# Channel-major output of the scan, and full-height products, in a two-layer kernel on eight cores

**Profile.** The page is one execution under the profiler, slowest core; times in us unless marked ns, Lnnn a source line. Parts: engine busy times, 40 slices in busy tenths (PEclk is TensorE's granted clock), DMA queues, the critical chain, the costliest instruction groups (busy, mean ns, idle before and its releaser), DMA issues. The chain is left out here.

```text
span 456.0 us, 8510 instructions; the slowest of 8 cores (445.4 to 456.0 us)
## 1 busy us (share of the span) xinstructions
PE 421.6 (92%) x3004; PEld 317.7 (70%) x3004; DVE 309.4 (68%) x658; ACT 222.6 (49%) x472; POOL 196.5 (43%) x240
## 2 busy tenths in 40 slices
PE   5899889889999999997989989988899999999996
PEld 2766666667777677775757668756678877787884
DVE  3695677977686877769455664489645776767543
ACT  2256434339355276442393323456334665666653
POOL 7230422852336425443455573443222455445530
PEclk9799999989999999999889999999758999999998
DMA  7920000000000000000000000032101222322100
GB/s 204 303 76 14 0 2 0 2 1 1 0 1 1 1 1 0 1 1 1 0 1 2 0 1 1 1 110 87 36 15 58 70 70 70 106 71 70 36 3 24
DMA packets 7789, 16.50 MB, mean 36 GB/s; under 512 B 1219, under 2 KB 4164, under 8 KB 7620
## 3 DMA queue, kind: packets, MB, share of 16 engines
q1 hardware_dynamic: 7600, 15.93, 11.5%
q10 hardware_dynamic: 148, 0.03, 0.1%
HBM read 15.70 MB, written 0.26 MB: 35 GB/s over the span
## 5 line engine op out<-in xcount | busy, mean ns | idle before, releaser
L209 DVE TENSOR_REDUCE part_max<-psum 128x1 f32<-128x512 f32 (+1 forms) x80 | 49.0, 632 | 25.7 <-PE psum L196 21.1
L1827 ACT ACTIVATE probs<-psum 128x512 f32<-128x512 f32 (+1 forms) x80 | 44.1, 553 | 43.3 <-PE psum L1691 26.0
L552 POOL TENSOR_TENSOR zs<-yv,zs 128x512 f32<-128x512 f32 x16 | 20.7, 1291 | 98.5 <-DVE yv L968 96.1
L1607 POOL TENSOR_TENSOR ex_lo<-ex_raw,ex_hi 128x768 fp32r<-128x768 f32 x22 | 40.7, 1849 | 46.0 <-ACT ex_hi L1799 45.9
L868 DVE SCALAR_TENSOR_TENSOR conv<-pre,small,conv 128x512 f32<-128x512 f32 x60 | 50.9, 906 | 0.2
L539 POOL TENSOR_TENSOR scan<-scan,decay 128x512 f32<-128x512 f32 x16 | 28.1, 1754 | 35.4 <-DVE scan L949 35.4
L103 PE MATMUL psum<-stage 128*128 128x512 f32 (+1 forms) x80 | 35.5, 444 | 3.5 <-DVE stage L850 3.2
L722 ACT ACTIVATE yT<-psum 128x512 f32<-128x512 f32 x16 | 9.5, 595 | 55.0 <-PE psum L1296 55.0
L717 ACT ACTIVATE scan<-psum 128x512 f32<-128x512 f32 x32 | 19.1, 598 | 27.0 <-PE psum L1255 26.9
L104 PE MATMUL psum<-stage 128*128 128x512 f32 (+1 forms) x80 | 32.2, 402 | 0.0
L105 PE MATMUL psum<-stage 128*128 128x512 f32 (+1 forms) x80 | 32.1, 402 | 0.0
(11 more groups left out here) (283 smaller groups left out, 1143.8 us busy)
## 6 DMA issues: line engine op xcount, KB each, us to landing
ex_raw<-in_experts SPq DMA_DIRECT2D x22, 384.0 KB, 3.1
scan<-in_factors SPq DMA_DIRECT2D x1, 2048.0 KB, 16.5
x<-in_u SPq DMA_DIRECT2D x3, 512.0 KB, 18.0
xc<-in_w_xbc SPq DMA_DIRECT2D x1, 640.0 KB, 8.7
zs<-in_w_zdt SPq DMA_DIRECT2D x1, 520.0 KB, 7.0
x<-in_u SPq DMA_DIRECT2D x2, 256.0 KB, 4.2
wo<-in_w_out SPq DMA_DIRECT2D x1, 512.0 KB, 20.1
k_parts<-in_w_own SPq DMA_DIRECT2D x1, 274.0 KB, 6.5
```

What stands on the lines that cost most here:

```text
L209: nc.vector.tensor_reduce(s.part_max[:, p % 2, sp % SPH, first // BANK:first // BANK + 1], s.psum[:, MAX_BANKS[u], 0:w], AX, ALU.max).then ...
L552: nc.gpsimd.tensor_tensor(zs[:, b % 2, j, :], yv[:, c % 2, :], zs[:, b % 2, j, :], ALU.mult).then_inc(y_ready, 1)
L1607: nc.gpsimd.tensor_tensor(w_lo[:, e % WRING, :], w_raw[:, e % RAWS, :], w_hi[:, e % WRING, :].bitcast(F32), ALU.subtract).then_inc(w_lo_re ...
L1827: nc.scalar.activation(probs[:, n % PRING, 0:w], psum[:, B_S + n % 2, 0:w], ACT.Exp, scale=float(DH) ** -0.5).then_inc(prob_ready, 1)
```

**Starting point.**

| | before |
|---|---|
| median of three runs | 454.81 us |
| the profiled execution, its time / its slowest core's span | 457.81 / 456.0 us |
| mean granted TensorE clock of that core | 0.955 |
| busy: TensorE, VectorE, ScalarE, GpSimd | 421.6, 309.4, 222.6, 196.5 us |
| TensorE busy, 75 to 130 / 185 to 240 / 240 to 290 us | 51.24 of 55 / 49.27 of 55 / 47.47 of 50 us |
| granted clock in these three stretches | 0.97 / 0.94 / 1.00 |
| TensorE's wait before the transposes of y, 60 to 290 us | 8.1 us in 4 waits |
| start to start of full-height F32R products of 512 columns (155.04, 155.27, 155.50 us) | 0.23 us |
| GpSimd's product of y and silu(z), all 16 | 20.7 us, 1291 ns each |

**Task.**

```python
xn = _layernorm(x)
x = x + mixer(xn) + (einsum('btd,rde->bte', xn, factors) / sqrt(8) + bias)
# mixer: z (512), x, B, C (512 + 64 + 64), dt (8 heads) = u @ W_in.T; x, B, C go through a 4-tap
# convolution and silu, dt through softplus
Acum = cumsum(dt * A)                                   # per head, within a chunk
Lmat = where(tri, exp(Acum_l - Acum_s), 0)
xdt = x * dt
Y_diag = einsum('ln,sn,hls,shp->lhp', C, B, Lmat, xdt)
states = einsum('sn,hs,shp->hpn', B, exp(Acum_last - Acum), xdt)     # decayed and summed over chunks
Y_off = einsum('ln,hpn,hl->lhp', C, prev_states, exp(Acum))
y = (Y_diag + Y_off + x * D_skip) * silu(z)
y = y * rsqrt(mean(y * y) + 1e-5) * norm_w              # over 512 channels
mixer = y @ W_out.T
```

**Patch.** The output y becomes channel-major: channels on partitions, in two PSUM banks, the side of 64 partitions chosen by the head's parity. The diagonal products take xdt as the stationary operand and write 64 partitions each. exp(Acum) is no longer applied by VectorE after the product but multiplied into C before it: two products of 128 rows spread Acum over the partitions (four heads on each half), ScalarE takes the exponential, GpSimd multiplies by C (held twice, on both halves), and eight products of 64x64 add to the same banks. The state is folded to 128x256, four heads on each half of the partitions. VectorE gates y from PSUM with a channel-major z; ScalarE squares, GpSimd adds the halves, and TensorE sums over channels by two one-column products. The transposes of y and their copy are gone. The tables of the segment product and the bias row are held over 128 partitions, zero where they do not belong. The z groups swap stationary and moving operand, and the B/C convolution of a block moves from chunk 1 to chunk 2 where no further block follows.

```diff
         never = sb("never", [P, P], BF16)
 
-        bias_rows, ones_r = sb("bias_rows", [BROWS, MIXW], F32R), ones[0:BROWS].bitcast(F32R)
+        bias_rows, ones_r = sb("bias_rows", [P, MIXW], F32R), ones[:].bitcast(F32R)
...
+
+            side, bank, col = h % 2 * HD, (B_YD, B_YO)[h // HG], h // 2 % 2 * P
+            return psum[side:side + HD, bank, col:col + P]
+
+        def half_heads(t):
+            return t.rearrange("p (h d) -> p h d", h=HG)
 
         def heads_at(c):
...
                                     ALU.mult).then_inc(diag_set, 1)
+            nc.gpsimd.tensor_tensor(off_left[:], ones[:, 0:NS].unsqueeze(1).broadcast_to([P, 2 * CH, NS]),
+                                    seg_side.unsqueeze(2).broadcast_to([P, 2 * CH, NS]), ALU.mult).then_inc(diag_set, 1)
...
-                nc.gpsimd.tensor_tensor(heads_of(xw), heads_of(xdt), decay[:, b % 2, 1, heads_at(n)].unsqueeze(2).broadcast_to([P, NH, HD]),
+                nc.gpsimd.tensor_tensor(heads_of(xw), heads_of(xdt), decay[:, b % 2, heads_at(n)].unsqueeze(2).broadcast_to([P, NH, HD]),
                                         ALU.mult).then_inc(xw_ready, 1)
                 wait(pool, state_ready, n)
-                nc.gpsimd.tensor_tensor(heads_of(state_d[:]), heads_of(state[0:NS, :]),
-                                        decay[0:NS, b % 2, 2, heads_at(n)].unsqueeze(2).broadcast_to([NS, NH, HD]), ALU.mult).then_inc(state_dec, 1)
...
+                nc.gpsimd.tensor_tensor(half_heads(state_d[:]), half_heads(state[:]),
+                                        total[:, b % 2, n % CH, :].unsqueeze(2).broadcast_to([P, HG, HD]), ALU.mult).then_inc(state_dec, 1)
+
+            def off_rows(n):
+
+                b, tok = n // CH, slice(n % CH * P, (n % CH + 1) * P)
+                pool.wait_ge(l_ready, 3 * n + 3)
+                pool.wait_ge(xc_ready, (XT + 2) * b + 3)
+                wait(pool, yoff_mm, n)
+                if n == 0:
+                    pool.wait_ge(fac_mm, 1)
+                nc.gpsimd.tensor_tensor(c_off.rearrange("p (h l) -> p h l", h=HG), off_decay[:, n % 2, :].rearrange("p (h l) -> p h l", h=HG),
+                                        cT[:, b % 2, tok].unsqueeze(1).broadcast_to([P, HG, P]), ALU.mult).then_inc(off_ready, 1)
+
+            def sum_squares(c):
+
+                pool.wait_ge(squares_ready, c + 1)
+                pool.wait_ge(state_mm, min(c + 1, NC))
+                nc.gpsimd.tensor_tensor(square_sums[:].rearrange("p a l -> p (a l)"), squares[:, 0:DI // 2], squares[:, DI // 2:DI], ALU.add).then_inc(sums_ready, 1)
 
             def y_scale(c):
-                pool.wait_ge(ss_ready, c + 1)
-                nc.gpsimd.tensor_tensor(yvar[:, c:c + 1], ss[:, c:c + 1], eps[:, 0:1], ALU.add).then_inc(pow_step, 1)
-                pool.wait_ge(pow_step, c + 1)
+                pool.wait_ge(yvar_ready, c + 1)
                 nc.gpsimd.tensor_tensor(yr[:, c:c + 1], yvar[:, c:c + 1], neg_half[:, 0:1], ALU.pow).then_inc(yr_ready, 1)
 
...
             for c in range(NC):
                 b, j = c // CH + 1, c % CH
-                gate(c)
+                if c >= 2:
+                    second_scale(c - 2)
+                if c + 1 < NC:
+                    off_rows(c + 1)
                 if c >= 1:
                     y_scale(c - 1)
-                if c >= 2:
-                    second_scale(c - 2)
...
                 if c + 1 < NC:
                     weigh(c + 1)
+                sum_squares(c)
...
                     nc.scalar.activation(cum_part[:], src[:, CUM_ROWS:CUM_ROWS + P], ACT.Copy, scale=seg_rest)
-                    nc.scalar.activation(decay[:, b % 2].rearrange("p a b -> p (a b)"), src[:, 0:3 * CH * NH], ACT.Exp).then_inc(ring_act, 1)
+                    nc.scalar.activation(decay[:, b % 2], src[:, 0:CH * NH], ACT.Exp)
+                    for side in range(2):
+                        half, here = slice(side * NS, (side + 1) * NS), src[side * NS:(side + 1) * NS, CH * NH:2 * CH * NH]
+                        i = nc.scalar.activation(total[half, b % 2], here.rearrange("p (c h) -> p c h", h=NH)[:, :, side * HG:(side + 1) * HG], ACT.Exp)
...
                     nc.scalar.activation(bT[0:NS, b % 2, :], conv[0:NS, KI, :], ACT.Silu, bias=conv_b[0:NS, KI:XT]).then_inc(xc_ready, 1)
-                    nc.scalar.activation(cT[0:NS, b % 2, :], conv[NS:P, KI, :], ACT.Silu, bias=conv_b[NS:P, KI:XT]).then_inc(xc_ready, 1)
+                    for side in range(2):
+                        nc.scalar.activation(cT[side * NS:(side + 1) * NS, b % 2, :], conv[NS:P, KI, :], ACT.Silu, bias=conv_b[NS:P, KI:XT]).then_inc(xc_ready, 1)
...
             def segment_exp(n, q):
-                act.wait_ge(seg_mm, 2 * n + q + 1)
-                wait(act, ydiag_mm, n - 1)
+                act.wait_ge(seg_mm, 3 * n + q + 1)
+                wait(act, y_mm, n - 1)
                 here = slice(q * BANK, (q + 1) * BANK)
                 nc.scalar.activation(lmat[:, n % 2, here], psum[:, B_SEG, :], ACT.Exp).then_inc(l_ready, 1)
 
-            def y_out(c):
-                act.wait_ge(ytr_mm, c + 1)
-                wait(act, out_mm, c - 1)
-                nc.scalar.activation(yT[:, c % 2].rearrange("p k l -> p (k l)"), psum[:, B_YO, :], ACT.Copy).then_inc(yT_ready, 1)
-
-            def square_sum(c):
-                act.wait_ge(y_ready, c + 1)
-
-                nc.scalar.activation(yv[:, c % 2, 0:DI // 2].bitcast(BF16), zs[:, c // CH % 2, c % CH, :], ACT.Square, scale=float(DI) ** -0.5, accum_out=ss[:, c:c + 1]).then_inc(ss_ready, 1)
+            def decay_exp(n):
+                act.wait_ge(seg_mm, 3 * n + 3)
+                wait(act, off_ready, n - 1)
+                nc.scalar.activation(off_decay[:, n % 2, :], psum[:, B_SEG, :], ACT.Exp).then_inc(l_ready, 1)
+
+            def square(c):
+                act.wait_ge(gated_ready, c + 1)
+                wait(act, sums_ready, c)
+                nc.scalar.activation(squares, gated[:, c % 2].rearrange("p k l -> p (k l)"), ACT.Square, scale=float(DI) ** -0.5).then_inc(squares_ready, 1)
 
             def values_of(b):
...
+            decay_exp(0)
+            taken(slots_0["z"][1:2])
             segment_exp(1, 0)
-            taken(slots_0["z"][1:2])
             segment_exp(1, 1)
             for k in range(XT):
                 conv_silu(0, k)
             gate_silus(0, Z_AHEAD)
...
-                nc.vector.tensor_scalar(seg_left[:, b % 2, :], cum_rows[:], seg_mine, seg_other, ALU.mult, ALU.add).then_inc(line_step, 1)
+                for j in range(CH):
+                    rows = slice(j * SEG_ROWS, (j + 1) * SEG_ROWS)
+                    i = nc.vector.tensor_scalar(seg_left[rows, b % 2, j, :], cum_rows[rows], seg_mine[rows], seg_other[rows], ALU.mult, ALU.add)
+                i.then_inc(line_step, 1)
...
-            def y_sum(c):
-
-                dve.wait_ge(yoff_mm, c + 1)
-                dve.wait_ge(ring_act, taken_by_act("cum", c // CH, 0))
-                wait(dve, ss_ready, c - 1)
-                y = yv[:, c % 2, :]
-                nc.vector.tensor_tensor(heads_of(y), heads_of(psum[:, B_YO, :]), decay[:, c // CH % 2, 0, heads_at(c)].unsqueeze(2).broadcast_to([P, NH, HD]),
-                                        ALU.mult).then_inc(yoff_in, 1)
-                dve.wait_ge(ydiag_mm, c + 1)
-                dve.wait_ge(yoff_in, c + 1)
-                nc.vector.tensor_tensor(y, psum[:, B_YD, :], y, ALU.add).then_inc(own_in, 1)
+            def gate(c):
+
+                b, tok = c // CH, slice(c % CH * P, (c % CH + 1) * P)
+                dve.wait_ge(y_mm, c + 1)
+                dve.wait_ge(zs_ready, Z_AHEAD + CH * b)
+                if not b:
+                    dve.wait_ge(ring_act, taken_by_act("z", 0, KI - 1))
+                wait(dve, out_mm, c - 1)
+                wait(dve, squares_ready, c - 1)
+                nc.vector.tensor_tensor(gated[:, c % 2].rearrange("p (a k) l -> p a k l", a=2),
+                                        psum[:, B_YD:B_YO + 1, 0:2 * P].rearrange("p a (k l) -> p a k l", k=2),
+                                        zs[:, b % 2, :, tok].rearrange("p (a k) l -> p a k l", a=2), ALU.mult).then_inc(gated_ready, 1)
 
             def next_state(c):
                 dve.wait_ge(state_mm, c + 1)
                 dve.wait_ge(state_dec, c + 1)
-                nc.vector.tensor_tensor(state[0:NS, :], psum[0:NS, B_ST, :], state_d[:], ALU.add).then_inc(state_ready, 1)
+                nc.vector.tensor_tensor(state[:], psum[:, B_ST, 0:HG * HD], state_d[:], ALU.add).then_inc(state_ready, 1)
+
+            def mean_square(c):
+                dve.wait_ge(state_mm, c + 2)
+                nc.vector.tensor_scalar(yvar[:, c:c + 1], psum[:, B_ST, HG * HD:HG * HD + 1], EPS, None, ALU.add).then_inc(yvar_ready, 1)
...
                 if c < NC:
-                    y_sum(c)
+                    gate(c)
                     next_state(c)
+                if 0 <= c - 1 < NC:
+                    mean_square(c - 1)
...
```

(140 more changed lines are left out.)

63 lines of the change are left out of this document (28 added, 35 removed).

**Forecast.** TensorE was taken to bound the scan. Minus 1.4, 0.5, 0.6 and 1.2, plus 2.0 gave minus 1.7 us per chunk, 27 us over sixteen; 5 us given back, likeliest 433 us, range 420 to 448.

**Outcome.** The edit saved 4.6% of the run time.

The changed kernel takes 432.81 us (median of four runs, 429.24 to 433.22) against 454.55 us before: ratio 0.954, 95% interval 0.949 to 0.960. It was timed again beside one of the experiments, at 432.6 us (ratio 0.949, 0.936 to 0.963). The kernel before, timed again beside the first four experiments, took 456.1 us, so a difference between two runs is uncertain by about 1.5 us.

A forecast was written before the change was run, and what follows sets the result against it.

The forecast's parts named there:

- new waits: TensorE waiting for decayed C from GpSimd and for sums of squares, plus a longer start: 5 us given back.
- Small products on both halves of the array at once: Diagonal products and state update on two column halves overlap: about 1.1 and 0.6 us, 1.2 us less per chunk.
- Products over 128 rows: Segment and bias products on 128 rows: 0.2 us off each, 0.6 us per chunk in the sum.
- Drains at the new changes of shape: TensorE drains where the tile shape changes within a chunk: 0.4 us added per chunk.
- What was removed: Per chunk: state product 1.02 us, four transposes of y about 0.4, the wait for VectorE ahead of them about 0.5.
- far from full: GpSimd and ScalarE were to stay about even in work and far from full; no size given.
- the two parts: Full-height rows, minus 0.6 us per chunk, and products on column halves, minus 1.2 us, added in one sum.

The follow-up runs named there:

- the first four experiments: Against the changed kernel: short rows again 441.9 us, small products grouped by tile 436.8, decay exponential behind the silus 438.5; against the kernel before: full rows alone 459.73.

**Why the prediction was right, and which of its terms were not.**

The prediction was 433 us, from a sum of 1.7 us per chunk less 5 us for new waits. The kernel took 432.8 us, where the kernel before took 454.6. The mechanism is the one forecast: TensorE sets the pace of the scan, and a chunk keeps it about 2 us less. The main cause of the 22 us is that work. On the fastest cores it fell by 25.9 us over the scan, and two parts of it were separated by runs.

- **Small products on both halves of the array at once.** The claim was that products written to different column halves overlap. It is shown. With all heads on one column half (half of y is left out), and stationary operands just as narrow, the diagonal products took 1.8 us per chunk instead of 0.92, the off-diagonal ones 1.02 instead of 0.60, and the kernel 443.8 us instead of 432.6. The overlap alone is worth about 11 us. The sizes forecast were a little pessimistic: 1.1, 0.7 and 0.6 us for diagonal, off-diagonal and state products were 0.92, 0.60 and 0.53. The Trainium skill's page "TensorEngine Tiling (Array Packing)", section "Key Properties", says that different tiles can load weights and multiply in parallel; by this measurement the case agrees.
- **Products over 128 rows.** 0.2 us were forecast for each of 48 products, read from the 0.43 us between the start of the 32-row product and the next. That distance stayed, 0.42 us. What fell is the distance ahead of the product, 0.31 us from the start of the mask product and now 0.03. One start later another 0.1 us fell. So it is about 0.4 us for each, twice the forecast, and the reading behind the term was the wrong one. With 32 and 33 rows put back in the changed kernel it took 441.9 us, 9 us more. On the fastest cores it is 8.1 us (432.8 for 424.7): TensorE's work in the scan grew by 12.2 us and its waits shrank by 6.0, and the scan began 2.0 us later. A core whose clock fell to 1.2 GHz at two block ends spanned 440.2 us. The same section of that page of the Trainium skill says that a change of tiling mode drains TensorE; a 32-row product between full-height ones is such a change, and the 0.4 us agree with it.
- **Drains at the new changes of shape, 0.4 us per chunk.** They are there, at 0.1 to 0.15 us for each of three changes. The first of the 64x64 products starts 0.20 us after the last record of the skip term, where those follow each other every 0.11. The first diagonal one comes 0.20 us after the last 64x64 one (0.09 between their groups), the first full-height one 0.31 us after the last of the state update (0.21 between its pairs). At the first two changes the second group is late by 0.05 us more. That is 0.4 us per chunk. But 0.3 of it already lies inside the distances of 0.60, 0.92, 0.53 and 0.47 us, so as a term on top of the products only 0.1 was due.
- **What was removed.** State product, transposes and the wait ahead of them were counted at 1.9 us; the wait, 8.1 us in all, is gone, and the state product was 0.86 us from start to start, not 1.02.
- **The new waits, 5 us with the start.** This is the step that missed, by more than half. The waits named were the wrong ones: that for decayed C came once, 0.9 us on the slowest core, and that for the sums of squares never. What came is the wait for xc at the block's end, 7.8 us in three where it was 1.2, and 3.1 us more at the start. ScalarE was forecast to be far from full, and over the whole kernel it is (223.6 us busy of 431.1). But at a block's end it has to do the exponential of the decay rows, a second copy of C and the silus, while TensorE arrives about 2 us earlier. The step over the block's end rose from 15.3 to 16.7 us where the others fell by 2. With the exponential moved behind the silus these waits fell to 5.1 us, a wait of 8.9 us for the bank it reads came up, and the kernel took 438.5 us.

So the time was met because errors cancel. On the fastest cores, TensorE's work in the scan (25.9 us) and the wait ahead of the transposes (8.1 us) came to 34.0 us less over fifteen steps, where 27 were forecast over sixteen chunks. Of these 13.3 us came back, and not 5: 13.0 us of new waits in the scan (6.6 more for xc, 2.6 for VectorE's x, 2.3 for the exponentials ahead of the decay rows, the rest smaller) and 2.3 us of a later start, less 2.0 us after the scan, which no term of the forecast held and most of which is clock.

The forecast also treated the two parts as a plain sum. They are not. With the full rows alone in the token-major kernel the chunk steps shrank by 0.4 to 0.8 us and one per block grew by 2.6, because the transposes then waited 13.2 instead of 8.1 us for VectorE's sum of y. Over the scan TensorE's work fell by 9.7 us and its waits grew by 10.1, and on the die with the higher clock the span fell by only 3 to 5 us. In the channel-major kernel, without that sum and those transposes, the same rows are worth 9 us. What the full rows alone bring over all eight cores stays open.

**What to carry to other kernels.**

Where TensorE is 97% busy, as from 130 to 185 us in the kernel before, read products by the distance from start to start. Look for operands of 64 columns or 64 rows that could sit on different halves of the array, and for short products that stand between full-height ones: they cost their neighbours, and zero rows are cheaper. Then ask, per stage and not on average, which engine is next: a saving of 2 us per chunk becomes a wait at the one chunk in four where another engine has its own queue of work.

**What the runs showed of the hardware that was not expected.**

- A product over 32 rows between full-height ones cost about 0.4 us more than the same product over 128 rows with zeros: 0.28 us ahead of it, and 0.1 us one start later. A change between full height, 64x64 and 128x64 products cost 0.1 to 0.15 us each time.
- Tiles overlap in either order of issue, but not equally. With the diagonal products grouped by column half, they and the state update took 1.95 us per chunk against 1.45 when alternating, below the 2.3 us that the same work takes without any overlap of the diagonal products (with all heads on one half: 89.42 to 91.74). In that grouped run a record of the state update on one half (88.08 us) starts ahead of diagonal records that stand before it in the program (88.19 and 88.40), so each half seems to keep its own order. The Trainium skill's page "TensorE: Matmul & The Clock Gate", Part 3, says that matmuls start strictly in program order; these records, and the one-column products at 90.78 us ahead of a diagonal one at 90.89 with all heads on one half, differ from it.
- Around the end of TensorE's wait of about 2 us for xc at the first two block ends its clock falls to 1.2 GHz, on some cores and not on others of the same run. Where it fell, the changed kernel spent about 3.5 us at that level, in all 13 cases of two profiles; with 32- and 33-row products it was about 7 or 10 us in all 12. After the third wait, of 3.3 us, both kernels spent about 7 us there. So the full rows also seem to bring the clock back sooner; why is not shown. The Trainium skill's page "TensorE: Matmul & The Clock Gate", Part 1, says that the level follows from how busy the engine has lately been; the fall around these waits agrees with it.
